# Delta rule on TensorE: another order of the matmuls, output heads at their own rows, gates in one load

## The chip, the core and the metric

One Trainium2 chip, one core. The metric is the device time of one execution in microseconds (us).

## The reference

Two layers over 16 sequences of 512 tokens, 128 features: linear attention and a mixture of experts, then a gated delta rule, attention and a second mixture of experts. The change touches the delta rule alone: 16 heads of 64, with a gate `g`, a rate `b`, and a convolution of four taps over q, k and v.

```python
qkvz = x @ W_in                      # q, k, v, z: 16 heads of 64 each
q, k, v = silu(causal_conv4(qkv));   q = l2norm(q) / 8;  k = l2norm(k)
def step(S, inp):                    # for each of 512 tokens
    S = S * exp(gt)
    pred = einsum('bhk,bhkv->bhv', kt, S)
    S = S + einsum('bhk,bhv->bhkv', kt, (vt - pred) * bt)
    return S, einsum('bhk,bhkv->bhv', qt, S)
y = rmsnorm(y) * norm_w * silu(z)
return y.reshape(B, T, KV) @ W_o     # added to x
```

## The kernel before

Five phases run one after the other; the third, `delta_phase`, holds all edits. It works on chunks of 64 tokens. Two sequences go side by side: sequence 0 on partitions 0 to 63, sequence 1 on 64 to 127 (`rows_of(b)`). Eight pairs of sequences with eight chunks each make 64 steps. The tokens of a chunk depend on each other through a 64x64 triangular matrix for each head, which is inverted in blocks: 16x16 blocks on GpSimd, blocks of 32 by the small matmuls `fourths`, `joined` and `joined_back` on TensorE, blocks of 64 by the matmuls of L1719 (w5) and L1729 (t5).

Each engine runs a program of its own. Its order inside an iteration is written out by hand, semaphores tie the engines together, and all steps are unrolled. An iteration works on several chunks at once: it ends chunk u-1 (`past`), solves chunk u (`now`), prepares chunk u+1 (`then`) and the keys of u+2 (`far`), and filters four blocks of the convolution for later chunks (`conv` 0 to 3).

TensorE's order in an iteration: ks (state against keys, L1601), kkq in two halves (keys against keys and queries, L1591), a transpose of sums, convolution 0 (L1581), fourths (L1617), project_v (L1607) with convolution 1, joined (L1626), convolution 2 and joined_back (L1635) between, w5 (L1719), convolution 3, t5 (L1729), z (L1735), sums of squares (L1650), the solving matmul (L1752), transposes, the state's update (L1781), the state product with the queries (L1601, into d_pa), the output projection (L1790), the output matmul `qk` times `y` (L1805), sums of squares again.

Around it: VectorE multiplies kkq by the decays (`at` L1851, `qk` L1853), filters the convolution (L1836), makes ktok (L1943), adds up o and the state. ScalarE copies between PSUM and SBUF: tt (L1506), w5 (L1497), yT (L1527, L1530), and applies silu (v and z at L1447). GpSimd inverts the 16x16 blocks and takes square roots. SyncE issues every DMA in one order: the eight stores `a_blocks`, the load `ablk` for GpSimd, tokens `hs` and `hn`, gates `gt`, then after the inversion the blocks `ti` and `tt`.

PSUM of the phase: `pa` has four banks, A (0, 1) for convolution blocks, kkq, the state product and the turned output, B (2, 3) for v, z, the turned keys and the output matmul. In this kernel the output rows of the upper eight heads are swapped: sequence 0 stands on partitions 64 to 127 there. So the output matmul goes in turn over both halves of its input rows and both halves of its output rows, while the solving matmul of L1752 keeps lower with lower and upper with upper. The swap needs the extra tokens `hn`, an extra row of gates with the halves exchanged, and three ScalarE instructions each for the square of q and for yT in place of one.

Of the kernel before, what the change touches and what calls it, by code (L numbers as in the profile page):

```python
# [10 lines left out]
P = 128  # L11
# [1002 lines left out]
def delta_phase(nc, x_in, x_out, h_t, gates, running, a_blocks, t_blocks, w_in, conv_t, norm_w, w_o):  # L1014
# [16 lines left out]
    with ExitStack() as ctx:  # L1031
# [19 lines left out]
        hs = sb("hs", [P, 2, TAPS - 1, P])  # L1051
        hn = sb("hn", [P, 2, 3, CH])
        gt = sb("gt", [P, 4, GATES // DH + 1, DH])
# [83 lines left out]

        def tokens_at(u, t, swapped=0):

            if t < TAPS - 1:  # L1140
                return hs[:, u % 2, t, :]
            return hn[:, u % 2, swapped:swapped + 2, :].rearrange("p x t -> p (x t)")
# [75 lines left out]
        def _(sp):  # L1218
# [10 lines left out]
            def load_gates(slot, s):  # L1229
                sp.dma_start(gt[:, slot, 0:GATES // DH, :].rearrange("p a h -> p (a h)"),  # L1230
                             gates[bass.ds(s, 1), :, :].rearrange("o p f -> p (o f)"))\
                  .then_inc(sem(f"gates_loaded{slot}"), 16)
                sp.dma_start(gt[:, slot, GATES // DH, 0:DJ], gates[bass.ds(s, 1), :, DH:DH + DJ].rearrange("o p f -> p (o f)"))\
                  .then_inc(sem(f"gates_loaded{slot}"), 16)
                for b in SEQS:
                    sp.dma_start(gt[rows_of(b), slot, GATES // DH, DJ:DH],
                                 gates[bass.ds(s, 1), rows_of(1 - b), DH + DJ:2 * DH].rearrange("o p f -> p (o f)"))\
                      .then_inc(sem(f"gates_loaded{slot}"), 16)
# [28 lines left out]
            def iteration(p, u):  # L1267
# [13 lines left out]
                if have(p, u + 2):  # L1281
# [3 lines left out]
                    for t in range(TAPS - 1):  # L1285
                        for b in SEQS:
                            sp.dma_start(hs[:, u % 2, t, CH * b:CH * b + CH],
                                         h_t[:, bass.ds(2 * pair + b, 1), c * CH + t:c * CH + t + CH]
                                         .rearrange("d o t -> d (o t)")).then_inc(sem(f"hs_loaded{u % 2}"), 16)
                    for x in range(3):  # L1290
                        sp.dma_start(hn[:, u % 2, x, :],
                                     h_t[:, bass.ds(2 * pair + x % 2, 1), c * CH + TAPS - 1:c * CH + TAPS - 1 + CH]
                                     .rearrange("d o t -> d (o t)")).then_inc(sem(f"hs_loaded{u % 2}"), 16)
# [123 lines left out]
        def _(act):  # L1417
# [9 lines left out]
            def square(u, kind):  # L1427
                n, here = tokens_of(u)
                to, of = sqT[:, kind, :, :].rearrange("p j (b t) -> p j b t", b=2), kq[:, n, :, kind, here, :, :]
# [25 lines left out]
            def iteration(p, u):  # L1455
# [93 lines left out]
        def _(pe):  # L1549
# [46 lines left out]
            def against_state(u, of, to, swapped=False):  # L1596
# [8 lines left out]
            def project_v(u, m, taps):  # L1605
                for t in taps:
                    last = pe.matmul(pa[:, B + m, :], tokens_at(u, t), wv[:, t, cols(m)],  # L1607
                                     start=(t == 0), stop=(t == TAPS - 1))
                if TAPS - 1 in taps:
                    last.then_inc(sem("v_sum"), 1)  # L1610

# [45 lines left out]
            def iteration(p, u):  # L1657
# [9 lines left out]
                if then:  # L1667
# [4 lines left out]
                    kkq(p, u + 1, 0)  # L1672
                    if past:
# [9 lines left out]
                if now:  # L1683
                    hold(sem("ti_loaded"), 16 * 6 * (i + 1))
                    if past:
                        hold(sem("x_used"), i - 1 + X_AHEAD)
                    fourths(u, 0)
                    fourths(u, 1).then_inc(sem("w4_sum"), 1)
                if then:
                    if isinstance(p, int) and not now:  # L1690
                        pe.wait_ge(sem("weights_ready"), 1)
                    hold(sem(f"hs_loaded{(u + 1) % 2}"), 16 * (TAPS * 2 + 1) * ((NCH // 2) * p + (u + 1) // 2 + 1))
# [29 lines left out]
                if cv:  # L1722
                    conv(p, u, 3)
                if now:
# [59 lines left out]
                if now and carried(u):  # L1784
                    hold(sem("yT_ready"), i)
                    against_state(u, queries, pa[:, A:A + 2, :], swapped=True).then_inc(sem("qs"), 1)
                if past:
                    hold(sem("yT_ready"), i)
                    for j in range(DJ):
                        last = pe.matmul(pb[:, 0, 0:D], yT[:, j, :], wo[:, j, :], start=(j == 0), stop=(j == DJ - 1))  # L1790
                    last.then_inc(sem("out_ready"), 1)
                if now:
# [24 lines left out]
        def _(dve):  # L1817
# [40 lines left out]
            def iteration(p, u):  # L1858
# [7 lines left out]
                if far:  # L1866
                    dve.wait_ge(sem(f"gates_loaded{(u + 2) % 4}"), 64 * ((NCH // 4) * p + (u + 2) // 4 + 1))
# [57 lines left out]
                if far:  # L1925
                    dve.wait_ge(sem("k_sums_turned"), n + 1)
                    wait(dve, sem("nr_ready"), n)
                    dve.wait_ge(sem(f"gates_loaded{(u + 2) % 4}"), 64 * ((NCH // 4) * p + (u + 2) // 4 + 1))
# [16 lines left out]
                if now and carried(u):  # L1945
                    dve.wait_ge(sem("qs"), carries(p, u))
                    dve.tensor_tensor(by_group(o[:, :]), by_head(pa[:, A:A + 2, :]),
                                      gt[:, u % 4, GATES // DH, :].rearrange("p (j g) -> p j g", g=2).unsqueeze(3)
# [3 lines left out]
                if now and kept(u):  # L1952
# [12 lines left out]
                if now:  # L1965
                    if carried(u):
                        dve.wait_ge(sem("qs_taken"), carries(p, u))
                    dve.wait_ge(sem("o_sum"), i + 1)
                    if carried(u):
                        last = dve.tensor_tensor(o[:, :], o[:, :], two(pa, B), ALU.add)  # L1970
                    else:
# [735 lines left out]
```

## Time and profile before

| | us |
|---|---|
| runs, median of 3 (lowest to highest) | 4231.2 (4217.25 to 4237.91) |
| profiled execution, its own time | 4257.77 |
| its span from first to last instruction | 4256.0 |
| TensorE matmuls busy | 3447.0 |
| VectorE busy | 2962.8 |
| ScalarE busy | 1981.2 |
| GpSimd busy | 1731.2 |

The busy times are of the profiled execution; matmuls are pipelined, and their ends are modelled. The delta phase's 64 steps lie between 1200 and 3575 us of the span.

### The profile page before, as it was taken

What the parts mean: (1) busy time and instruction counts of PE and PEld (TensorE: products, weight loads), DVE (VectorE), ACT (ScalarE), POOL (GpSimd) and SP (SyncE); (2) the same over time, 40 slices, a digit from 0 to 9 for tenths busy, and PEclk for the clock granted to TensorE, in tenths of its full rate; (3) what the DMA queues carried; (4) which work ended last, traced back from release to release, by engine and by line L of the source; (5) the groups of instructions that cost most, each with busy time, mean ns of one, the idle gap of its engine ahead of it and who ended that gap; (6) DMA issues with size and microseconds to landing.
All of it is one profiled execution on the core that took longest, in us unless ns stands there. A gap on an engine that the chain in (4) does not pass through costs nothing. (4 is left out here: it accounts for less than half of the span.)

```text
span 4256.0 us, 157279 instructions
## 1 busy us (share of the span) xinstructions
PE 3447.0 (81%) x66853; PEld 2400.4 (56%) x66853; DVE 2962.8 (70%) x5641; ACT 1981.2 (47%) x4087; POOL 1731.2 (41%) x2586
## 2 busy tenths in 40 slices
PE   5888888865379999999999999999999984888760
PEld 3555555534256666666666666666666663655530
DVE  4666676734367877777787778777777753588848
ACT  1322222225255555555555555555555532577740
POOL 1333333321046565566555555655556552000001
PEclk8999999975589999999999999999999986899975
DMA  0222222237222222222222222222222221011115
GB/s 28 49 51 52 52 53 47 57 56 82 75 39 50 56 56 52 55 53 53 54 54 53 55 47 55 53 55 55 55 52 55 51 39 60 20 26 29 29 22 156
DMA packets 718793, 222.34 MB, mean 52 GB/s; under 512 B 560849, under 2 KB 691865, under 8 KB 717721
## 3 DMA queue, kind: packets, MB, share of 16 engines
q1 hardware_dynamic: 718104, 212.29, 25.6%
q8 instruction: 538, 8.81, 0.9%
q14 instruction: 151, 1.23, 0.1%
HBM read 157.78 MB, written 54.29 MB: 50 GB/s over the span
## 5 line engine op out<-in xcount | busy, mean ns | idle before, releaser
L1836 DVE SCALAR_TENSOR_TENSOR d_acc<-d_pa,d_cq,d_acc 128x512 f32<-128x512 f32 x576 | 431.4, 749 | 39.2 <-ACT d_acc L1424 23.4
L1607 PE MATMUL d_pa<-d_wv,d_hs 128*128 128x512 f32 x768 | 419.5, 673 | 6.2 <-issue 4.8
L1401 POOL TENSOR_TENSOR d_prod<-d_ablk,d_tblk 128x15 f32<-128x15 f32 (+7 forms) x960 | 342.3, 357 | 183.5 <-DMA d_ablk<-a_blocks 110.7
L1405 POOL TENSOR_TENSOR d_tblk<-d_tblk,d_prod 128x28 f32<-128x28 f32 (+7 forms) x896 | 348.8, 389 | 70.1
L1391 POOL TENSOR_TENSOR d_f<-d_ms,d_mhalf 128x16 f32<-128x16 f32 x64 | 239.3, 3739 | 332.5 <-DVE d_ms L1890 332.5
L1386 POOL TENSOR_TENSOR d_dd<-d_dd,d_allowed 128x1024 f32<-128x1024 f32 x64 | 151.1, 2361 | 427.0 <-DVE d_dd L1869 427.0
L1581 PE MATMUL d_pa<-d_hq,d_wqk 128*128 128x259 f32 x768 | 228.0, 421 | 92.5 <-DVE d_acc L1836 65.6
L1424 ACT ACTIVATE d_acc<-d_pa,d_cq 128x512 f32<-128x512 f32 x192 | 132.0, 687 | 338.9 <-PE d_pa L1581 337.3
L266 POOL TENSOR_TENSOR a_act<-a_act,a_cws 128x512 f32<-128x512 f32 x128 | 160.6, 1269 | 277.6 <-DMA a_cws<-cw_rows 171.1
L1836 DVE SCALAR_TENSOR_TENSOR d_acc<-d_pc,d_cq,d_acc 128x512 f32<-128x512 f32 x192 | 144.2, 751 | 112.1 <-ACT d_acc L1424 107.5
L1383 POOL TENSOR_TENSOR d_nr<-d_n,d_half_power 128x16 f32<-128x16 f32 x64 | 192.3, 3004 | 71.8 <-DVE d_n L1929 71.4
L1607 PEld LDWEIGHTS d_pa<-d_wv,d_hs 128*128 128x128 f32 x768 | 142.2, 205 | 124.4 <-issue 115.8
L1581 PEld LDWEIGHTS d_pa<-d_hq,d_wqk 128*128 128x128 f32 x768 | 137.0, 198 | 126.2 <-issue 109.0
L300 ACT ACTIVATE a_sil<-a_gp 128x512 f32<-128x512 f32 x144 | 86.0, 598 | 262.4 <-PE a_gp L385 262.2
L387 PE MATMUL a_up<-a_bhT,a_wu 128*128 128x512 f32 x288 | 157.2, 628 | 61.8 <-DVE a_act L579 60.7
L2280 PE MATMUL e_xp<-e_w,e_yT 128*128 128x512 f32 x256 | 154.4, 688 | 47.3 <-ACT e_part L2166 47.3
L1442 ACT ACTIVATE d_kq<-d_acc 128x512 f32<-128x512 f32 x256 | 160.0, 625 | 64.3 <-DVE d_acc L1836 62.9
L2446 DVE TENSOR_REDUCE e_moe<-e_part 128x128 f32<-128x1152 f32 x64 | 136.5, 2133 | 64.2 <-ACT e_part L2166 56.6
L2166 ACT ACTIVATE e_part<-e_xp,e_rt 128x128 f32<-128x128 f32 x512 | 143.7, 358 | 67.2 <-PE e_xp L2280 65.9
L458 PE MATMUL a_gp<-a_wd,a_act 128*128 128x128 f32 x1152 | 164.8, 307 | 9.4 <-POOL a_act L266 5.9
L458 PEld LDWEIGHTS a_gp<-a_wd,a_act 128*128 128x128 f32 x1152 | 160.0, 222 | 17.6 <-issue 16.0
L385 PE MATMUL a_gp<-a_bhT,a_wg 128*128 128x512 f32 x288 | 165.2, 656 | 1.7 <-DVE a_xo L710 0.9
(387 smaller groups left out, 8693.7 us busy)
## 6 DMA issues: line engine op xcount, KB each, us to landing
a_cws<-cw_rows SPq DMA_DIRECT2D x32, 1024.0 KB, 10.1
d_dd<-running SPq DMA_DIRECT2D x128, 256.0 KB, 4.3
t_blocks<-d_tblk SPq DMA_DIRECT2D x128, 128.0 KB, 1.7
d_hs<-h_t SPq DMA_DIRECT2D x384, 32.0 KB, 2.8
a_blocks<-d_at SPq DMA_DIRECT2D x512, 16.0 KB, 1.8
d_ablk<-a_blocks SPq DMA_DIRECT2D x64, 128.0 KB
d_tt<-t_blocks SPq DMA_DIRECT2D x512, 16.0 KB
d_hn<-h_t SPq DMA_DIRECT2D x192, 32.0 KB, 2.0
```

The source lines that it names most:

```text
L266: pool.tensor_tensor(act_sb[:, b, :], act_sb[:, b, :], cws[:, m % 2, b, :], ALU.mult)\
L385: pe.matmul(gp[:, :], wg[:, b, :], bhT[:, m % 2, :], start=True, stop=True).then_inc(sem("gate_sum"), 1)
L387: pe.matmul(up[:, :], wu[:, b, :], bhT[:, m % 2, :], start=True, stop=True).then_inc(sem("up_sum"), 1)
L458: last = pe.matmul(gp[:, c * P:(c + 1) * P], act_sb[:, b, c * P:(c + 1) * P], wd[:, b, :], start=(b == 0), stop=(b == NB))
L1383: pool.tensor_tensor(nr[:, :], n4[:, :], half_power[:, :], ALU.pow).then_inc(sem("nr_ready"), 1)
L1391: pool.tensor_tensor(f[:, :], ms[:, :], mhalf[:, :], ALU.pow).then_inc(sem("f_ready"), 1)
L1401: link(pool.tensor_tensor(prod[:, 0:n, 0:s + 1], ablk[:, s, s + 1:SB].unsqueeze(2).to_broadcast([P, n, s + 1]), tblk[:, 0, s, 0:s + 1].uns ...
L1405: link(pool.tensor_tensor(tblk[:, 0, s + 1:SB, 0:s + 1], tblk[:, 0, s + 1:SB, 0:s + 1], prod[:, 0:n, 0:s + 1], ALU.subtract))
L1442: act.activation(kq[:, n, j, kind, :, :, :].rearrange("p c b t -> p b c t"), acc[:, e % 2, :].rearrange("p (b c t) -> p b c t", b=2, t=CH) ...
L1581: last = pe.matmul(raw(e)[:, b, 0:QH], wqk[:, col * P:(col + 1) * P], hq[:, n, b, :], start=True, stop=True)
L1607: last = pe.matmul(pa[:, B + m, :], tokens_at(u, t), wv[:, t, cols(m)], start=(t == 0), stop=(t == TAPS - 1))
L1836: last = dve.scalar_tensor_tensor(out=own, in0=raw(e)[:, :, t:t + QT], scalar=cq[:, t, col:col + 1], in1=own, op0=ALU.mult, op1=ALU.add)
```

## The change

- The output rows of the upper heads are no longer swapped. The output matmul (L1805) goes head by head with `rows_of(b)` on both sides, in two halves of eight heads that each raise `o_sum`; VectorE adds each half on its own and adds the projection's result after that instead of before.
- `hn` and `tokens_at` go; the last tap's tokens are a fourth row of `hs`: eight DMAs in place of nine. The gates come in one DMA in place of four, and the extra row goes.
- The square of q and the copy yT are one ScalarE instruction each in place of three.
- TensorE's order: the fourths stand between the halves of kkq, ahead of convolution 0, in place of behind it; z's first half stands ahead of t5 and its second half behind, in place of both behind; the output projection stands behind the output matmul in place of ahead of it.

```diff
@@ -1048,9 +1048,8 @@
-        hs = sb("hs", [P, 2, TAPS - 1, P])
-        hn = sb("hn", [P, 2, 3, CH])
-        gt = sb("gt", [P, 4, GATES // DH + 1, DH])
+        hs = sb("hs", [P, 2, TAPS, P])
+        gt = sb("gt", [P, 4, GATES // DH, DH])
...
@@ -1227,15 +1220,9 @@
-                sp.dma_start(gt[:, slot, 0:GATES // DH, :].rearrange("p a h -> p (a h)"),
+                sp.dma_start(gt[:, slot, :, :].rearrange("p a h -> p (a h)"),
...
-                sp.dma_start(gt[:, slot, GATES // DH, 0:DJ], gates[bass.ds(s, 1), :, DH:DH + DJ].rearrange("o p f -> p (o f)"))\
-                  .then_inc(sem(f"gates_loaded{slot}"), 16)
-                for b in SEQS:
-                    sp.dma_start(gt[rows_of(b), slot, GATES // DH, DJ:DH],
...
@@ -1282,15 +1269,11 @@
-                    for t in range(TAPS - 1):
+                    for t in range(TAPS):
...
-                    for x in range(3):
-                        sp.dma_start(hn[:, u % 2, x, :],
...
@@ -1426,14 +1409,8 @@
-                if kind == 0:
-                    act.activation(to, of, ACT.Square).then_inc(sem("k_squared"), 1)
-                else:
-                    act.activation(to[:, 0:DJ // 2, :, :], of[:, 0:DJ // 2, :, :], ACT.Square)
-                    for b in SEQS:
-                        last = act.activation(to[:, DJ // 2:DJ, 1 - b, :], of[:, DJ // 2:DJ, b, :], ACT.Square)
-                    last.then_inc(sem("q_squared"), 1)
+                act.activation(sqT[:, kind, :, :].rearrange("p j (b t) -> p j b t", b=2), kq[:, n, :, kind, here, :, :],
+                               ACT.Square).then_inc(sem("k_squared" if kind == 0 else "q_squared"), 1)
...
@@ -1524,11 +1501,8 @@
-                    act.activation(yT[:, 0:DJ // 2, :].rearrange("p j t -> p (j t)"), pa[:, A, :], ACT.Copy)
-                    swapped = pa[:, A + 1, :].rearrange("p (j b t) -> p j b t", b=2, t=CH)
-                    for b in SEQS:
-                        last = act.activation(yT[:, DJ // 2:DJ, CH * b:CH * b + CH], swapped[:, :, 1 - b, :], ACT.Copy)
-                    last.then_inc(sem("yT_ready"), 1)
+                    act.activation(yT[:, :, :].rearrange("p j t -> p (j t)"), two(pa, A), ACT.Copy)\
+                       .then_inc(sem("yT_ready"), 1)
@@ -1593,21 +1567,24 @@
-                            rows = rows_of(1 - b) if swapped and j >= DJ // 2 else rows_of(b)
-                            last = pe.matmul(to[rows, g, j * DHD:(j + 1) * DHD], of(u, pair_of(g), j, b),
+                            last = pe.matmul(to[rows_of(b), g, j * DHD:(j + 1) * DHD], of(u, pair_of(g), j, b),
...
+            def project_z(u, m):
+                return pe.matmul(pa[:, B + m, :], hs[:, u % 2, TAPS - 1, :],
+                                 wz[:, cols(m)], start=True, stop=True)
@@ -1670,6 +1647,13 @@
                     kkq(p, u + 1, 0)
+                if now:
+                    hold(sem("ti_loaded"), 16 * 6 * (i + 1))
+                    if past:
+                        hold(sem("x_used"), i - 1 + X_AHEAD)
+                    fourths(u, 0)
+                    fourths(u, 1).then_inc(sem("w4_sum"), 1)
+                if then:
                     if past:
                         hold(sem("o_ready"), i)
...
@@ -1721,6 +1699,9 @@
                     conv(p, u, 3)
+                if then:
+                    hold(sem("v_taken"), 2 * k + 2)
+                    project_z(u + 1, 0)
...
@@ -1730,11 +1711,7 @@
                 if then:
-                    hold(sem("v_taken"), 2 * k + 2)
-                    for m in HALVES:
-                        last = pe.matmul(pa[:, B + m, :], tokens_at(u + 1, TAPS - 1, swapped=m),
-                                         wz[:, cols(m)], start=True, stop=True)
-                    last.then_inc(sem("z_sum"), 1)
+                    project_z(u + 1, 1).then_inc(sem("z_sum"), 1)
@@ -1797,15 +1769,18 @@
-                    for x in range(HH):
-                        for m in HALVES:
-                            h = HH * m + x
+                    for m in HALVES:
+                        for h in range(HH * m, HH * m + HH):
                             for b in SEQS:
-                                to = rows_of(1 - b) if m else rows_of(b)
-                                last = pe.matmul(pa[to, B + m, x * DHD:(x + 1) * DHD],
+                                last = pe.matmul(pa[rows_of(b), B + m, (h % HH) * DHD:(h % HH + 1) * DHD],
...
-                    last.then_inc(sem("o_sum"), 1)
+                        last.then_inc(sem("o_sum"), 1)
+                if past:
+                    hold(sem("yT_ready"), i)
+                    for j in range(DJ):
+                        last = pe.matmul(pb[:, 0, 0:D], yT[:, j, :], wo[:, j, :], start=(j == 0), stop=(j == DJ - 1))
+                    last.then_inc(sem("out_ready"), 1)
@@ -1957,20 +1932,21 @@
+                if now:
+                    if carried(u):
+                        dve.wait_ge(sem("qs_taken"), carries(p, u))
+                    for m in HALVES:
+                        dve.wait_ge(sem("o_sum"), 2 * i + m + 1)
+                        if carried(u):
+                            last = dve.tensor_tensor(o[:, cols(m)], o[:, cols(m)], pa[:, B + m, :], ALU.add)
+                        else:
+                            last = dve.tensor_copy(o[:, cols(m)], pa[:, B + m, :])
+                    last.then_inc(sem("o_ready"), 1)
                 if past:
...
```

Left out are the waits on `gates_loaded`, the gate row that VectorE reads for the state product, and the old places of what is moved.

## Rows read from the trace of the kernel before

**Rows 1.** The page: busy us (share) xinstructions; one DMA queue: packets, MB, share.

```profile
PE 3447.0 (81%) x66853; PEld 2400.4 (56%) x66853; DVE 2962.8 (70%) x5641; ACT 1981.2 (47%) x4087; POOL 1731.2 (41%) x2586
...
q8 instruction: 538, 8.81, 0.9%
```

**Rows 2.** Windows: length, each engine's busy us, granted clock, DMA share, GB/s.

```profile
2234.20:2275.80 41.60, 37.10 (x951) 26.16 (x954) 29.88 (x41) 20.58 (x35) 23.51 (x37) 0.92 0.28 54
1250.00:3430.00 2180.00, 2019.57 (x54323) 1454.33 (x54320) 1685.55 (x2322) 1215.93 (x2015) 1271.17 (x2086) 0.98 0.29 53
```

**Rows 3.** TensorE's waits, 1250 to 3430 us: total, times, longest.

```profile
PE d_pb L1617 <- issue: 41.4, 25, 2.5
PE d_pb L1729 <- ACT d_w L1497: 28.2, 59, 1.5
PE d_pa L1581 <- DVE d_qk L1853: 20.6, 45, 1.0
...
PE d_pa L1591 <- issue: 19.6, 23, 1.7
```

**Rows 4.** TensorE's timeline, 2236 to 2256: start, us, instructions, [idle <-releaser].

```profile
2244.24 1.25 PE L1591 MATMUL d_pa<-d_kq 64*64 64x128 f32 x34 [1.40 <-issue]
...
2247.14 0.91 PE L1617 MATMUL d_pb<-d_ti,d_at 32*32 32x16 f32 x86
2249.99 0.82 PE L1617 MATMUL d_pb<-d_ti,d_at 32*32 32x16 f32 x42 [1.95 <-issue]
```

**Rows 5.** SyncE's own waits, same stretch and columns as rows 3.

```profile
SPq L1223 <- DVE d_at L1851: 63.3, 32, 3.9
```

**Rows 6.** TensorE's groups, same stretch: count, busy us, mean ns, idle before.

```profile
L1752 PE MATMUL d_pc<-d_r,d_tt 64*64 64x64 f32 x3792 | 123.8, 220 | 0.0
...
L1805 PE MATMUL d_pa<-d_y,d_qk 64*64 64x64 f32 x3840 | 71.1, 221 | 2.0 <-DVE d_ktok L1943 1.9
```

**Rows 7.** Timeline of TensorE, 2200 to 2245 us, columns as in rows 4.

```profile
2210.69 1.26 PE L1617 MATMUL d_pb<-d_ti,d_at 32*32 32x16 f32 x128
2211.97 2.81 PE L1607 MATMUL d_pa<-d_wv,d_hs 128*128 128x512 f32 x6
...
2224.98 1.14 PE L1581 MATMUL d_pa<-d_hq,d_wqk 128*128 128x259 f32 x4
2226.58 1.20 PE L1729 MATMUL d_pb<-d_tt,d_w 32*32 32x32 f32 x64 [0.46 <-ACT d_w L1497]
2227.71 1.98 PE L1735 MATMUL d_pa<-d_wz,d_hn 128*128 128x512 f32 x4
...
2234.22 1.16 PE L1781 MATMUL d_pc<-d_y,d_ktok 64*64 64x64 f32 x64
2235.62 1.16 PE L1601 MATMUL d_pa<-d_state,d_kq 64*64 64x64 f32 x64 [0.24 <-ACT d_yT L1530]
```

**Rows 8.** Timeline of VectorE, 2200 to 2245 us.

```profile
2210.01 0.68 DVE L1853 TENSOR_TENSOR d_qk<-d_dd,d_pa 128x512 f32<-128x512 f32 x1
...
2222.07 2.32 DVE L1836 SCALAR_TENSOR_TENSOR d_acc<-d_pa,d_cq,d_acc 128x512 f32<-128x512 f32 x3
...
2235.52 1.23 DVE L1943 TENSOR_TENSOR d_ktok<-d_pa,d_wr 128x1024 f32<-128x1024 f32 x1 [0.30 <-PE d_pc L1781]
```

**Rows 9.** Timeline of ScalarE, 2200 to 2245 us.

```profile
2227.82 1.19 ACT L1506 ACTIVATE d_tt<-d_pb 32x512 f32<-32x512 f32 x2 [0.30 <-PE d_pb L1729]
2229.73 1.03 ACT L1447 ACTIVATE d_z<-d_pa 128x1024 f32<-128x1024 f32 x1 [0.73 <-PE d_pa L1735]
```

**Rows 10.** Timeline of SyncE's DMA issues, 2205 to 2250 us.

```profile
2235.50 3.97 SPq L1318 DMA_DIRECT2D d_ti<-t_blocks  x6
```

**Rows 11.** Timeline of SyncE's DMA issues ahead of the first step.

```profile
1100.50 0.58 SPq L1230 DMA_DIRECT2D d_gt<-gates  x1
...
1102.73 1.23 SPq L1242 DMA_DIRECT2D d_dd<-running  x2
```

**Rows 12.** Timeline of VectorE, 1095 to 1120 us.

```profile
1114.70 1.23 DVE L1821 TENSOR_TENSOR d_wv<-d_wv,d_r 128x1024 f32<-128x1024 f32 x1 [35.40 <-DMA d_r<-in_conv_t]
```

More of the change, by code:

```diff
@@ L1136, in queries @@
             return kq[rows, n, j, 1, here, b, :]
[L1138 to L1142, printed above, removed]
         def raw(e):
@@ L1229, in load_gates @@
             def load_gates(slot, s):
-                sp.dma_start(gt[:, slot, 0:GATES // DH, :].rearrange("p a h -> p (a h)"),
+                sp.dma_start(gt[:, slot, :, :].rearrange("p a h -> p (a h)"),
                              gates[bass.ds(s, 1), :, :].rearrange("o p f -> p (o f)"))\
                   .then_inc(sem(f"gates_loaded{slot}"), 16)
-                sp.dma_start(gt[:, slot, GATES // DH, 0:DJ], gates[bass.ds(s, 1), :, DH:DH + DJ].rearrange("o p f -> p (o f)"))\
-                  .then_inc(sem(f"gates_loaded{slot}"), 16)
-                for b in SEQS:
-                    sp.dma_start(gt[rows_of(b), slot, GATES // DH, DJ:DH],
-                                 gates[bass.ds(s, 1), rows_of(1 - b), DH + DJ:2 * DH].rearrange("o p f -> p (o f)"))\
-                      .then_inc(sem(f"gates_loaded{slot}"), 16)
             def load_running(slot, s):
@@ L1289, in iteration @@
                                          .rearrange("d o t -> d (o t)")).then_inc(sem(f"hs_loaded{u % 2}"), 16)
-                    for x in range(3):
-                        sp.dma_start(hn[:, u % 2, x, :],
-                                     h_t[:, bass.ds(2 * pair + x % 2, 1), c * CH + TAPS - 1:c * CH + TAPS - 1 + CH]
-                                     .rearrange("d o t -> d (o t)")).then_inc(sem(f"hs_loaded{u % 2}"), 16)
                 if have(p, u) and have(p, u + 3) and (not isinstance(p, int) or i >= 1):
@@ L1594, in kkq, with against_state @@
                 last.then_inc(sem("kkq"), 1)
-            def against_state(u, of, to, swapped=False):
+            def against_state(u, of, to):
                 for j in range(DJ):
@@ L1606, in project_v @@
                 for t in taps:
-                    last = pe.matmul(pa[:, B + m, :], tokens_at(u, t), wv[:, t, cols(m)],
+                    last = pe.matmul(pa[:, B + m, :], hs[:, u % 2, t, :], wv[:, t, cols(m)],
                                      start=(t == 0), stop=(t == TAPS - 1))
@@ L1682, in iteration @@
                     conv(p, u, 0)
[L1683 to L1688, printed above, removed]
                 if then:
@@ L1691, in iteration @@
                         pe.wait_ge(sem("weights_ready"), 1)
-                    hold(sem(f"hs_loaded{(u + 1) % 2}"), 16 * (TAPS * 2 + 1) * ((NCH // 2) * p + (u + 1) // 2 + 1))
+                    hold(sem(f"hs_loaded{(u + 1) % 2}"), 16 * TAPS * 2 * ((NCH // 2) * p + (u + 1) // 2 + 1))
                     hold(sem("qk_read"), 2 * k + 2)
@@ L1785, in iteration @@
                     hold(sem("yT_ready"), i)
[L1786 to L1791, printed above, removed]
+                    against_state(u, queries, pa[:, A:A + 2, :]).then_inc(sem("qs"), 1)
                 if now:
@@ L1866, in iteration @@
                 if far:
-                    dve.wait_ge(sem(f"gates_loaded{(u + 2) % 4}"), 64 * ((NCH // 4) * p + (u + 2) // 4 + 1))
+                    dve.wait_ge(sem(f"gates_loaded{(u + 2) % 4}"), 16 * ((NCH // 4) * p + (u + 2) // 4 + 1))
                     dve.wait_ge(sem(f"running_loaded{u % 2}"), 32 * ((NCH // 2) * p + (u + 2) // 2 + 1))
@@ L1927, in iteration @@
                     wait(dve, sem("nr_ready"), n)
-                    dve.wait_ge(sem(f"gates_loaded{(u + 2) % 4}"), 64 * ((NCH // 4) * p + (u + 2) // 4 + 1))
+                    dve.wait_ge(sem(f"gates_loaded{(u + 2) % 4}"), 16 * ((NCH // 4) * p + (u + 2) // 4 + 1))
                     dve.tensor_scalar(as_heads(n4[:, :]), sums_of_heads(0), L2_EPS, None, ALU.add).then_inc(sem("n4_ready"), 1)
@@ L1947, in iteration @@
                     dve.tensor_tensor(by_group(o[:, :]), by_head(pa[:, A:A + 2, :]),
-                                      gt[:, u % 4, GATES // DH, :].rearrange("p (j g) -> p j g", g=2).unsqueeze(3)
+                                      gt[:, u % 4, 1, :].rearrange("p (j g) -> p j g", g=2).unsqueeze(3)
                                       .to_broadcast([P, DJ, 2, DHD]), ALU.mult).then_inc(sem("qs_taken"), 1)
@@ L1964, in iteration @@
                     dve.tensor_tensor(xo[:, :], xt[:, :], pb[:, 0, 0:D], ALU.add).then_inc(sem("x_used"), 1)
[L1965 to L1971, printed above, removed]
-                        last = dve.tensor_copy(o[:, :], two(pa, B))
-                    last.then_inc(sem("o_ready"), 1)
                 made[part] += links[0]
```

1 line of the change is left out of this document (removed).

## Prediction

> **What bounds the kernel now.** I read the page first, then the stretches of the delta rule by window, then TensorE's waits there, then single steps. TensorE is busy 81% of the span, and its program is long: 66853 matmuls and as many weight loads [rows 1]. All edits lie in the delta phase; from 1250 to 3430 us, 60 of its 64 steps, TensorE is busy 2019.57 of 2180.00 us [rows 2], 36.3 us a step. So a microsecond more on TensorE counts unless a wait that exists today swallows it, and the waits are few [rows 3]: 28.2 us for ScalarE's w5 copy (L1729), 20.6 us for VectorE's qk (L1581), and two rows of "issue", in which nothing that the profile records is late: 41.4 us at the fourths (L1617) and 19.6 us at kkq (L1591).
>
> The "issue" rows are the key. In the step at 2234 us TensorE stops in the middle of kkq and again in the middle of the fourths [rows 4]. Between the two restarts (2244.24 and 2249.99) lie 34 kkq matmuls, one transpose, four of the convolution and 86 fourths: 125, each with its weight load. The queue named instruction moved 538 packets and 8.81 MB, 16 KB each [rows 1]; 133,706 matmuls and weight loads over 538 packets are 248 a packet, that is 124 matmuls. I infer that TensorE's instructions arrive in packets of about 125 matmuls, that the next is fetched while one runs, and that TensorE stops where a packet runs out before the next is there. In that pair the reload took 5.75 us, and the packet itself ran 3.8 us (5.75 less the stop of 1.95). That step took 41.60 us at a granted clock of 0.92; over all 60 steps the clock is 0.98 [rows 2].
>
> A second chain is nearly as long: SyncE issues the block stores, GpSimd inverts, SyncE reloads. Of 60 steps SyncE found its input late in 32 [rows 5]; in the others SyncE itself was late.
>
> **The change, part by part.**
>
> *Output matmul over two quadrants.* The old order cycles through both halves of the rows and both halves of the outputs. The new one keeps lower rows with lower outputs and upper with upper, which is the order that L1752 has today, on the same 64x64 shapes. L1752 takes 123.8 us for 3792 records, L1805 71.1 us for 3840 [rows 6]; per 64 records 2.09 and 1.19. Cost 0.90 us a step, 64 steps: +58. The Trainium skill (TensorE: Matmul & The Clock Gate, Part 3: Packing small matmuls) says that a weight load overlaps running matmuls only if its row group differs. Row groups alternate in both orders, so by that rule the edit is free and the sum 58 lower; rows 6 show the same alternation at 2.09 us, so I follow the row and keep the rule as a rival.
>
> *Output projection behind that matmul.* Its 2 us stood before the output matmul and covered VectorE's ktok, which that matmul waits for (kw_ready). The update ends at 2235.38 [rows 7], ktok runs 2235.52 to 2236.75 [rows 8], and with the hand-over of 0.14 us seen between those two the matmul may start at 2236.89. The state product (1.16 us, L1601) would end at 2236.6 to 2236.8. A wait of 0.1 to 0.3 us in 48 steps: 0 to +14, I take +12. The projection's result is added later on VectorE, by 0.28 us behind the output sum; nothing on TensorE waits for that before the fourths of the next step.
>
> *One ScalarE copy of yT.* The state product idles 0.24 us for three copies [rows 7]. A single 128x1024 copy from PSUM takes 1.03 us (z's, [rows 9]), so perhaps half of it goes: -7 in 56 steps, bounds 0 and -13.
>
> *z split around t5.* z's first half hides the w5 wait: -28. But t5's ScalarE copies, after which the sums of squares may start, were hidden by all of z. t5 ends at 2227.78 [rows 7], the copies end at 2229.01 [rows 9], the hand-over makes that 2229.15; half of z (1.98/2) ends at 2228.77. A new wait of 0.4 to 0.5 us in 62 steps, +30. Net +2, from -28 to +10.
>
> *Fourths between the halves of kkq.* Convolution 0 no longer waits for the first qk: -21. The second half of kkq comes later, so project_v waits for the second qk: VectorE's at and qk (0.68 each [rows 8]) and two hand-overs make 1.6 us, against 1.4 us of TensorE work between (1.14 of it the convolution [rows 7]): 0 to 0.3 us, I take +12. And VectorE is the later one from there on: from the end of its second qk (2210.69) to the end of the third filter (2224.39) it needs 13.70 us [rows 8]; TensorE goes from project_v (2211.97) to convolution 3, which waits for that filter, in 13.01 [rows 7]. Today project_v starts 1.28 us behind the qk, afterwards 0.14: convolution 3 is 0 to 0.7 us early. Half of that in 58 steps: +20. A later second half of kkq also delays the block stores, the inversion and the ti load that the fourths hold. ti is issued from 2235.50 to 2239.47 [rows 10], and the fourths move up by about 2 us against that; the longer step pays for it, and I price it at nothing, which is a risk.
>
> *Instruction packets.* 128 fourths last 1.26 us [rows 7]. Today they follow the whole kkq and convolution 0 and precede project_v's long matmuls. Now ks, half of kkq, all fourths and the other half of kkq stand together. A packet of 125 that begins at kkq runs 1.9 us (32 kkq matmuls at 1.0 [rows 4], 93 fourths at 0.9), one that begins with the fourths 1.25 us, one that begins in the middle of ks 2.15 us. About 150 starting places from the sums of squares to the middle of the fourths have such packets, mean 1.9 us; that is 150/125 = 1.2 a step. A usual reload is near 3.7 us, because packets that run 3.8 us stop in 25 of 60 steps only [rows 3, 4]. So 1.2 x (3.7 - 1.9) = 2.1 us a step where the two rows cost 61.0/60 = 1.0 today: +1.1 in 60 steps, +66. Bounds: 0 if the fetch runs further ahead than I infer; at a reload of 4.6 us, halfway to the 5.75 seen, 3.2 a step, +134. The Trainium skill (Runtime: NRT & Kernel Launch, Instruction fetch mechanics) calls the crossing of such 16 KB blocks mostly hidden; by that the term is nil, and with it the next one. The 61 us of rows 3 speak against it in this kernel.
>
> *Clock.* The mean of 0.98 over 2180 us is 44 us of lost TensorE time [rows 2] beside 61 us of those waits, 0.7 for each microsecond; not every wait is followed by the lower level of 1.2 GHz, so 66 us more waiting cost about 35 (0 to 90).
>
> *Fewer DMAs.* In a step SyncE issues four DMAs fewer, in the stretch before it waits for the inversion anyway [rows 5]: 0. At the start of the phase one load of gates takes from 1100.50 to 1102.73, 0.58 of it for the DMA that stays [rows 11]: four loads, 6.6 us earlier for all that SyncE issues behind, and VectorE waits for just that (35.40 us for d_r [rows 12]): -7. The single square of q ends earlier than anything waits: 0.
>
> **Sum.** 58 + 12 - 7 + 2 - 21 + 12 + 20 + 66 + 35 - 7 = +170. The profiled execution has a span of 4256.0 and a time of 4257.8 us, 26.6 us above the median of the runs, 4231.2. It would come to about 4428; on the runs' scale 4231 + 170, say 4400.
>
> **The rivals.**
>
> (A) The packets cost no more than today: 170 - 66 - 35 = +69, 4300. For it: only 48 such waits in 60 steps today. Against: 125 matmuls between two stops.
>
> (B) The two quadrants are free, because the row groups alternate: 170 - 58 - 12 = +100, 4331. Against it stands L1752's own row.
>
> (C) Faster. VectorE, not TensorE, sets the stretch from the update to project_v: it works without a gap there and releases project_v by its second qk. Then the output matmul and the packets are paid out of waiting, and what stays is z's 28 us, the yT copy and the gates: -42, 4189. It decides if the second qk ends no later behind the update than today. Against: that qk needs the second half of kkq, now behind 128 fourths, and today TensorE waits only 20.6 us in 60 steps there.
>
> (D) Longer reloads, 4.6 us: +134 and about 70 for the clock: +273, 4504.
>
> **Chances.** Forecast 0.60 (4350 to 4450 its own range), A 0.16, B 0.05, C 0.05, D 0.12, about no change 0.02. The shown runs lie within 0.25% of their median, so 0.5% (21 us) is about what can be told from no change. C is faster, the remainder same, all others slower; 4290 to 4490 leaves out C, the upper part of D and a little of A.
>
> **What would show it.** The output matmul at 2.1 us a step; waits for w5 gone, new waits of TensorE for the tt copy, for ktok and for the second qk of 0.1 to 0.5 us a step each; "issue" at the fourths and the second half of kkq up from 61 to about 125 us; a lower mean clock; steps near 38.9 us. I am wrong if "issue" stays, if the fourths wait for ti, or if TensorE waits for convolution filters by more than 0.7 us a step.

## The result and the profile after

The changed kernel takes 4331.2 us (median of 4, 4315.1 to 4340.5), the one before 4224.3 (median of 4): 107 us slower, ratio 1.0254, 95% interval 1.0226 to 1.0283. The prediction said 4400, from 4290 to 4490. The profiled execution took 4336.2 us; the profiled one of before (4257.8) lies some 34 us above the median of its runs, so differences between the two profiles come out smaller than those between medians.

TensorE's waits after, 1250 to 3430 us, the stretch of [rows 3] (total us, times, longest):

```profile
PE d_pb L1594 <- issue: 48.9, 42, 2.3
PE d_pb L1627 <- ACT d_tt L1483: 36.3, 57, 0.8
PE d_pa L1775 <- DVE d_ktok L1918: 23.9, 37, 1.7
PE d_pa L1565 <- issue: 21.1, 15, 1.9
PE d_pa L1580 <- DVE d_qk L1828: 12.4, 33, 0.8
PE d_pb L1612 <- issue: 10.1, 11, 1.9
PE d_pa L1574 <- ACT d_yT L1504: 8.4, 7, 1.2
```

L1594 are now the fourths, L1565 kkq, L1627 the sums of squares, L1775 the output matmul, L1580 project_v, L1612 joined_back, L1574 the state products. Against [rows 3], w5's wait (28.2) and convolution 0's for qk (20.6) are gone, and tt, ktok and the second qk have come. All rows of "issue" in this stretch add up to 91.1 us after and to 77.9 us before; below I call these waits stops. In two kernels of the experiments that are timed like the one before they add up to 66.7 and 62.7 us, so 77.9 is on the high side. The prediction's own sign, the rows of issue at the fourths and kkq up from 61 to about 125 us, did not come: they are 70.0 (48.9 + 21.1).

The same stretch by window (TensorE's busy time, instructions, granted clock, DMA share, GB/s), for [rows 2]:

```profile
1250.00:3430.00 2180.00, 2001.38 (x52003) 0.97 0.26 50
```

Two groups of TensorE there, for [rows 6] (the solving matmul is now L1729):

```profile
L1775 PE MATMUL d_pa<-d_y,d_qk 64*64 64x64 f32 x3648 | 121.2, 219 | 27.6 <-DVE d_ktok L1918 23.9 <-issue 3.6
L1729 PE MATMUL d_pc<-d_r,d_tt 64*64 64x64 f32 x3648 | 118.7, 219 | 0.0
```

The output matmul is as dear as the solving matmul, 2.13 us per 64 records against 1.19. Read alone, this looks like the cause. The experiments show that it isn't.

VectorE's wait at the first tap, for [rows 12], fell from 35.40 to 28.6 us, the earlier loads behind the gates:

```profile
DVE d_wv L1796 <- DMA d_r<-in_conv_t: 40.4, 4, 28.6
```

### The profile page after: what moved, and what is told of

Same layout as the page of the kernel before. It is cut to its first block and busy times, and to the rows that moved or that the text cites. A ratio compares the mean times of both kernels' runs of the same rounds, so it can differ in the third digit from the quotient of the medians.

```text
span 4334.2 us, 156831 instructions
## 1 busy us (share of the span) xinstructions
PE 3509.5 (81%) x66853; PEld 2468.0 (57%) x66853; DVE 2967.2 (68%) x5705; ACT 1961.4 (45%) x3831; POOL 1715.7 (40%) x2586
## 5 line engine op out<-in xcount | busy, mean ns | idle before, releaser
L1580 PE MATMUL d_pa<-d_wv,d_hs 128*128 128x512 f32 x1024 | 526.1, 649 | 17.5 <-DVE d_qk L1828 17.5
L1388 POOL TENSOR_TENSOR d_tblk<-d_tblk,d_prod 128x28 f32<-128x28 f32 (+7 forms) x896 | 337.6, 377 | 70.2
L1580 PEld LDWEIGHTS d_pa<-d_wv,d_hs 128*128 128x128 f32 x1024 | 196.4, 205 | 214.7 <-issue 208.1
L1555 PE MATMUL d_pa<-d_hq,d_wqk 128*128 128x259 f32 x768 | 240.2, 440 | 67.6 <-DVE d_acc L1811 60.2
L1826 DVE TENSOR_TENSOR d_at<-d_dd,d_pa 128x512 f32<-128x512 f32 x128 | 88.0, 688 | 234.6 <-PE d_pa L1565 234.6
L1555 PEld LDWEIGHTS d_pa<-d_hq,d_wqk 128*128 128x128 f32 x768 | 149.5, 216 | 98.0 <-issue 77.4
L1565 PE MATMUL d_pa<-d_kq 64*64 64x128 f32 x4096 | 159.7, 293 | 23.0 <-issue 22.3
L1513 ACT ACTIVATE d_sums<-d_pb 128x128 f32<-128x128 f32 x64 | 17.7, 277 | 341.1 <-PE d_pb L1627 341.1
```

The source lines that it names most:

```text
L1388: link(pool.tensor_tensor(tblk[:, 0, s + 1:SB, 0:s + 1], tblk[:, 0, s + 1:SB, 0:s + 1], prod[:, 0:n, 0:s + 1], ALU.subtract))
L1555: last = pe.matmul(raw(e)[:, b, 0:QH], wqk[:, col * P:(col + 1) * P], hq[:, n, b, :], start=True, stop=True)
L1565: last = pe.matmul(pa[rows_of(b), (B if m else A) + g, (j % 4) * P:(j % 4 + 1) * P] .rearrange("p (a t) -> p a t", a=2), keys(u, pair_of(g ...
L1580: last = pe.matmul(pa[:, B + m, :], hs[:, u % 2, t, :], wv[:, t, cols(m)], start=(t == 0), stop=(t == TAPS - 1))
```

## The experiments

Each kernel was timed against the kernel before on the same chip, whose medians there were 4223.6, 4223.9 and 4216.1 us; "of before" means that ratio with its interval, and us slower are counted from these medians.

### One part of the change at a time

**Two quadrants alone.**

```diff
-                    for x in range(HH):
-                        for m in HALVES:
+                    for m in HALVES:
+                        for x in range(HH):
```

> The kernel before with one edit: the output matmul takes its heads half by half instead of alternately, so that neighbouring instructions reach two quadrants of the array and no longer four. Theory A (the price of two quadrants): the row of the output matmul goes from 71.1 us to about 125 us for the same 3840 instructions (1.19 to about 2.1 us a step), all of it on TensorE's path in a step, so the kernel is 45 to 60 us slower. Theory B (instruction packets): the stream has the same length and order of kinds, so the stops stay as they are and the time within 10 us. Theory C (slack): the output matmul gets longer, but the waits behind it (VectorE's o addition, the next step's state products) swallow it: 0 to 20 us slower.

Measured: 4226.3 us, 1.0007 of before (0.9989 to 1.0026). TensorE's group, its stops and the window:

```profile
L1805 PE MATMUL d_pa<-d_y,d_qk 64*64 64x64 f32 x3840 | 114.7, 221 | 0.0
```

```profile
PE d_pb L1617 <- issue: 32.6, 19, 2.6
...
PE d_pa L1591 <- issue: 3.6, 8, 0.8
```

```profile
1250.00:3430.00 2180.00, 2056.37 (x54786) 0.98 0.28 54
```

The matmul costs 43.6 us more TensorE time than in [rows 6], and the kernel isn't slower. The waits that theory C named did not swallow it. The stops took a good part: all rows of issue fall from 77.9 to 46.9 us, at kkq from 19.6 to 3.6. Against the two like-timed kernels above (66.7 and 62.7 us) the fall is 16 to 20 us, and what makes up the rest of the 43.6 us is not located. The instructions are as many as before, but they are used up more slowly just ahead of the stretch that stops.

**Fourths early alone.**

```diff
                     kkq(p, u + 1, 0)
+                if now:
...
+                    fourths(u, 0)
+                    fourths(u, 1).then_inc(sem("w4_sum"), 1)
+                if then:
...
                     conv(p, u, 0)
-                if now:
...
-                    fourths(u, 0)
-                    fourths(u, 1).then_inc(sem("w4_sum"), 1)
```

> The kernel before with one edit: the block of 32x32 matmuls that makes the fourths (L1617) stands between the two kkq blocks, as in the changed kernel, and no longer behind convolution 0. Theory A: convolution 0 no longer waits for VectorE's read of the kkq sums (20.6 us goes), and a wait of about 12 us comes up at the first value projection instead; with the stops as they were the kernel is within 15 us of before, rather faster. Theory B (packets): the stops grow, as between the two kernels, from 78 us to 95 us, and the kernel is 5 to 20 us slower. Theory C: VectorE gets the second kkq sums 2.1 us later in each step and sets the step's end, which costs 30 us or more.

Measured: 4355.3 us, 1.0317 (1.0286 to 1.0347): 132 us slower, more than the whole change. Theories A and B had this far too low. C's "30 us or more" holds the time, but the waiting isn't where C puts it: project_v waits 3.9 us for qk in the whole stretch. Its waits, the whole stretch and two steps by window, and a piece of the timeline (start, us, instructions, idle before):

```profile
PE d_pb L1617 <- issue: 87.7, 54, 3.0
PE d_pa L1591 <- issue: 30.4, 21, 2.4
...
PE d_pa L1607 <- DVE d_qk L1854: 3.9, 11, 0.5
```

```profile
2883.50:2924.31 40.81, 36.81 (x939) 0.92 0.27 51
3116.74:3152.62 35.88, 33.69 (x939) 1.00 0.28 52
...
1250.00:3430.00 2180.00, 1981.95 (x51784) 0.95 0.27 51
```

```profile
2938.20 1.06 PE L1617 MATMUL d_pb<-d_ti,d_at 32*32 32x16 f32 x105 [0.94 <-issue]
2939.19 0.88 PE L1591 MATMUL d_pa<-d_kq 64*64 64x128 f32 x23
2941.84 0.90 PE L1591 MATMUL d_pa<-d_kq 64*64 64x128 f32 x9 [1.76 <-issue]
2942.67 0.47 PE L1655 MATMUL d_pb<-d_ident,d_sums 128*128 128x128 f32 x1
2942.93 1.94 PE L1581 MATMUL d_pa<-d_hq,d_wqk 128*128 128x259 f32 x4
```

From one restart to the next stop run 105 fourths and 23 kkq matmuls: 128. The restarts lie 3.64 us apart, and the 128 matmuls themselves take 1.9 us. All rows of issue sum to 137.3 us. Behind the stop convolution 0 takes 1.94 us, where a convolution of this shape took 1.14 in [rows 7]. In the step from 2883.50, with stops of 1.91 us in the fourths and 1.06 us in joined_back, the granted clock is 0.92; the step from 3116.74, with one stop of 1.0 us, has a mean clock of 1.00 and is 4.9 us shorter. Over all steps of the kernel before it is the same: the 25 steps whose longest stop is under 0.5 us all have a mean clock of 1.00 and take 34.7 us on average, the 24 with a stop of 1.5 us or more have 0.95 and 38.8 us. So a stop is paid for twice, in waiting and behind it in the clock.

What TensorE waits for at a stop can be read from the trace's DMA records. The stop of 1.76 us above ends at 2941.84; a packet of the queue named instruction had landed at 2940.52, and no other lands between 2936.70 and 2948.54. All 91 stops of 0.5 us or more in this kernel's stretch end 1.2 to 2.0 us behind the landing of such a packet, as do all 48 in the kernel before (1.2 to 1.9) and all 69 in the changed one (1.2 to 1.6). The 74 waits of that length in the changed kernel that the profile puts down to another engine or a DMA end anywhere from 0.0 to 6.5 us behind one. So the packets that the prediction inferred are there, and the stops are waits for them.

**z split alone**, first half ahead of t5.

```diff
+                    hold(sem("v_taken"), 2 * k + 2)
+                    pe.matmul(pa[:, B, :], tokens_at(u + 1, TAPS - 1, swapped=0),
+                              wz[:, cols(0)], start=True, stop=True)
...
                     last.then_inc(sem("t5_sum"), 1)
...
-                    for m in HALVES:
-                        last = pe.matmul(pa[:, B + m, :], tokens_at(u + 1, TAPS - 1, swapped=m),
...
+                    pe.matmul(pa[:, B + 1, :], tokens_at(u + 1, TAPS - 1, swapped=1),
+                              wz[:, cols(1)], start=True, stop=True).then_inc(sem("z_sum"), 1)
```

> The kernel before with one edit: the first half of the z projection stands ahead of the t5 block, the second half behind it, as in the changed kernel. Theory A: the wait of t5 for w5 (28.2 us) goes to nearly nothing, and as much or more comes back as a wait of the matmul with the squares for tt (37.5 us in the changed kernel, none shown in the one before): 0 to 15 us slower. Theory B: no instruction more, stops alike, within 10 us either way. Rival D: the filled wait is a gain, 15 to 28 us faster, and the wait for tt in the changed kernel comes from something else.

Measured: 4225.3 us, 1.0010 (0.9988 to 1.0031). The wait moves from w5 to tt, as theory A had it:

```profile
PE d_pb L1650 <- ACT d_tt L1506: 37.9, 60, 0.7
...
PE d_pb L1733 <- ACT d_w L1497: 0.9, 2, 0.5
```

**Output projection behind alone**, on VectorE too.

```diff
-                    last.then_inc(sem("out_ready"), 1)
...
                     last.then_inc(sem("o_sum"), 1)
+                if past:
+                    hold(sem("yT_ready"), i)
...
+                    last.then_inc(sem("out_ready"), 1)
...
-                    dve.tensor_tensor(xo[:, :], xt[:, :], pb[:, 0, 0:D], ALU.add).then_inc(sem("x_used"), 1)
...
                     last.then_inc(sem("o_ready"), 1)
...
+                    dve.tensor_tensor(xo[:, :], xt[:, :], pb[:, 0, 0:D], ALU.add).then_inc(sem("x_used"), 1)
```

> The kernel before with one edit: the output projection stands behind the output matmul on TensorE, and VectorE's xo addition behind the o addition. Theory A: the output matmul now meets the ktok result before it is there (24.7 us of waits in the changed kernel), which the output projection used to cover: 12 to 25 us slower. Rival E: the o addition comes earlier, so that the next step's second kkq block and the squares find o ready sooner, and this gives back the wait: within 8 us. Theory B: stops alike, within 8 us.

Measured: 4216.3 us, 0.9988 (0.9968 to 1.0009). The wait for ktok comes as theory A had it, and yet nothing is lost; the ranges of rival E and theory B hold the time, and which of them is at work this run does not tell.

```profile
PE d_pa L1800 <- DVE d_ktok L1943: 20.6, 39, 1.7
```

### Undone, combined, halved

**The changed kernel with the fourths back behind convolution 0.**

```diff
                     kkq(p, u + 1, 0)
-                if now:
...
-                    fourths(u, 0)
-                    fourths(u, 1).then_inc(sem("w4_sum"), 1)
...
                     conv(p, u, 0)
+                if now:
...
+                    fourths(u, 0)
+                    fourths(u, 1).then_inc(sem("w4_sum"), 1)
```

> The changed kernel with one edit undone: the fourths stand behind convolution 0 again. Theory P (TensorE's instructions come in packets, and the stretch from the state products to the end of kkq is used up faster than packets arrive once the fourths stand in it): stops (rows of issue) fall from about 100 us in the whole phase to 75 us or less, the granted clock rises to 0.98, and the time is within 15 us of the kernel before, 4210 to 4240. Theory A (the costs of the prediction add up: two quadrants 58, ktok 23, tt 10): only the fourths' own share goes, and the time stays above 4290.

Measured: 4231.2 us, 1.0008 (0.9991 to 1.0025). The whole loss goes with this one block.

```profile
PE d_pb L1627 <- ACT d_tt L1483: 37.8, 60, 0.7
PE d_pa L1774 <- DVE d_ktok L1917: 25.1, 40, 1.7
...
PE d_pb L1594 <- issue: 13.9, 9, 1.9
```

```profile
1250.00:3430.00 2180.00, 2049.58 (x54656) 0.99 0.27 52
```

The waits for tt and ktok stand as in the changed kernel and the output matmul still goes over two quadrants; all rows of issue sum to 29.7 us.

This pair gives the block's own price with all other edits in. Between the solving matmuls of the same 60 steps the changed kernel takes 112 us more (2285.6 against 2173.6): 65 us more stops (96.3 against 30.9), and 53 us more TensorE time for the same 54556 recorded matmuls, at a clock of 0.97 against 0.99; other waits are 4 us less.

**Fourths early and two quadrants**: the first two diffs at once.

> The kernel before with two edits at once: the fourths between the kkq blocks (alone 132 us slower) and the output matmul over two quadrants (alone no change in time, 44 us more TensorE work). Theory P: the slower output matmul lets packets catch up ahead of the dense stretch, so its 55 us of work is paid for in fewer stops: within 20 us of the fourths alone, 4335 to 4375. Theory A: with no slack left, the 55 us add to the 132 us: 4395 to 4420.

Measured: 4331.9 us, 1.0244 (1.0221 to 1.0267), the time of the changed kernel. Against the kernel with the fourths alone (1.0286 to 1.0347) the dearer output matmul does not add 55 us; it takes 23 off. Rows of issue sum to 104.4 us in place of 137.3.

```profile
PE d_pb L1617 <- issue: 65.0, 51, 2.8
PE d_pa L1591 <- issue: 27.7, 17, 2.4
```

**Half the fourths early.**

```diff
                     kkq(p, u + 1, 0)
...
+                    fourths(u, 0)
...
                     conv(p, u, 0)
...
-                    fourths(u, 0)
                     fourths(u, 1).then_inc(sem("w4_sum"), 1)
```

> The kernel before with one edit: only the first half of the fourths stands between the kkq blocks, the second half stays behind convolution 0. Theory P: the dense stretch grows by half as many instructions (64 of the 128 matmuls), so the loss is a part of the 132 us: 20 to 90 us slower, issue between 78 and 150 us. Rival G (what hurts is not the number of instructions but that the second kkq block and VectorE's reads come later, or that w4 comes earlier): with w4's sum released at its old place the loss goes to nothing, within 10 us, or stays at 100 us or more.

Measured: 4232.5 us, 1.0019 (1.0002 to 1.0036): 8 us. Theory P's size missed; rival G's first reading has this time. Stops sum to 85.7 us. The loss is far from proportional to the early instructions. This run alone leaves open whether their number or w4's release decides; the next ones bear on it.

**Fourths between the taps of the value projection.**

```diff
-                    fourths(u, 0)
-                    fourths(u, 1).then_inc(sem("w4_sum"), 1)
...
-                    project_v(u + 1, 0, range(TAPS))
+                    project_v(u + 1, 0, (0, 1))
...
+                    fourths(u, 0)
+                    fourths(u, 1).then_inc(sem("w4_sum"), 1)
...
+                    project_v(u + 1, 0, (2, 3))
```

> The kernel before with one edit: the fourths stand in the middle of the first value projection (two taps ahead of them, two behind), where long matmuls of 128x512 leave the instruction supply much time. Theory P: the stops at the fourths (41.4 us) go almost wholly and those of the whole phase fall to 50 us or less; VectorE gets the fourths 2.7 us later and has that much slack in most steps: 5 to 50 us faster than before. Rival F (VectorE's chain sets the step): VectorE's filters come later by what the fourths are late, and TensorE waits for them: 20 to 80 us slower, with new waits of TensorE for w4 or for convolution filters.

Measured: 4223.6 us, 0.9995 (0.9979 to 1.0011). Neither range holds the time, and both theories saw half of it: stops fall to 51.9 us, and convolutions now wait for VectorE's filters, which stand behind w4 in VectorE's program.

```profile
PE d_pa L1581 <- DVE d_acc L1838: 34.4, 81, 0.6
PE d_pb L1617 <- issue: 21.6, 23, 1.5
```

### Instructions added, nothing moved

```diff
                     fourths(u, 0)
+                    fourths(u, 0)
```

> The kernel before, nothing moved, but the first half of the fourths is issued twice in a row (the same values into the same place), so that 64 more small matmuls a step stand at the end of the dense stretch. By their duration (0.65 us a step) they cost 42 us. Theory P: they also use up half a packet more ahead of the long matmuls, so stops grow at the fourths: 42 us and 30 to 90 us more, 4295 to 4355. Rival G (the loss came from moving data earlier or later, not from the number of instructions): 42 us or less, 4225 to 4270.

Measured: 4388.1 us, 1.0419 (1.0394 to 1.0443): 172 us for 42 us of work.

```diff
                     joined(0)
+                    joined(0)
```

> The kernel before, nothing moved, but the first half of the joined block is issued twice in a row: as many more small matmuls of the same size a step (64, 0.70 us, 45 us in all) as in the other padded kernel, here between the long matmuls of the value projection. Theory P: the packets have time there, the stops grow little: 45 us or less, 4235 to 4275, and at least 30 us faster than the kernel padded at the fourths. Rival G: the two padded kernels take the same time within 15 us.

Measured: 4336.1 us, 1.0287 (1.0254 to 1.0321): 120 us for 45 us of work. The stops of the first and of the second kernel:

```profile
PE d_pb L1617 <- issue: 98.2, 50, 2.6
```

```profile
PE d_pb L1617 <- issue: 34.9, 19, 2.9
...
PE d_pb L1626 <- issue: 25.5, 25, 2.2
```

The padding also weighs a packet: the queue of instructions moves 570 packets in either kernel where it moved 538 [rows 1]. The 4096 matmuls more, each with its weight load, fill 32 packets more, 128 matmuls each.

```profile
q8 instruction: 570, 9.34, 0.9%
```

Rival G falls: in the first kernel nothing is moved and nothing comes earlier, and it loses more than any other. Theory P has the order right (the place at the fourths is 52 us dearer) and both sizes too low: the place that I called sparse gets 25 stops of its own at L1626. 64 more matmuls are half a packet in every step wherever they stand. In the second kernel the profiles place the loss: over the same 60 steps it takes 92 us more than the one before (2290.0 against 2197.9), 70 of them TensorE time, of which some 42 are the added work and the rest goes with a clock of 0.96 against 0.97, and 18 stops. The other 28 us of the 120 are about what the profiled execution of the kernel before lies above its median.

### Versions that beat both

The kernel before with the fourths in two parts, and with o's transposes ahead of the keys' besides:

```diff
+                    fourths(u, 0)
                     conv(p, u, 0)
...
-                    fourths(u, 0)
-                    fourths(u, 1).then_inc(sem("w4_sum"), 1)
...
-                    project_v(u + 1, 0, range(TAPS))
+                    project_v(u + 1, 0, (0,))
+                    fourths(u, 1).then_inc(sem("w4_sum"), 1)
+                    project_v(u + 1, 0, (1, 2, 3))
...
+                    last.then_inc(sem("o_turned"), 1)
...
                     turn_keys(u + 2).then_inc(sem("k_turned"), 1)
...
-                    last.then_inc(sem("o_turned"), 1)
```

> A version meant to be faster: the kernel before with the fourths taken apart (first half ahead of convolution 0, where TensorE waits 20.6 us for qk; second half behind the first tap of the value projection), and the transposes of o ahead of those of the keys, so that the copy of yT (22.7 us of waits) is covered by them. Theory P: the qk and yT waits go (40 us), the stops stay near 75 us since the dense stretch is cut twice: 4180 to 4205. If the stops grow instead because TensorE no longer waits for anything else, the time stays at 4215 to 4235.

Measured: 4193.6 us, 0.9946 (0.9929 to 0.9964). The waits for yT are down from 20.0 to 4.6 us, and stops sum to 54.0. The gain is 0.5%, clear of its interval; the two edits in it were not timed apart.

The changed kernel with the fourths and transposes at these places, and besides the projection ahead of the output matmul again (VectorE's addition with it) and z whole behind t5:

```diff
-                    project_z(u + 1, 0)
...
                     last.then_inc(sem("t5_sum"), 1)
...
+                    project_z(u + 1, 0)
                     project_z(u + 1, 1).then_inc(sem("z_sum"), 1)
...
+                    last.then_inc(sem("out_ready"), 1)
...
                         last.then_inc(sem("o_sum"), 1)
...
-                    last.then_inc(sem("out_ready"), 1)
```

> A version meant to be faster: the changed kernel with the fourths taken apart in the same way, the transposes of o ahead of those of the keys, the output projection ahead of the output matmul again, and z whole behind t5. It keeps the two quadrants, the single copy of yT, the gates in one load. Theory P: of the waits left in the kernel with the fourths put back (tt 39, ktok 27, qk 20, yT 14 us) most go, w5's 30 us come back, and the two-quadrant matmul goes on giving the packets time: 4170 to 4205. If the packets are then the bound, 4210 to 4235.

Measured: 4184.0 us, 0.9916 (0.9891 to 0.9941), the fastest here, about 145 us under the changed kernel. What it waits for now:

```profile
PE d_pb L1594 <- DMA d_ti<-t_blocks: 36.7, 22, 3.8
PE d_pb L1709 <- ACT d_w L1474: 29.2, 61, 1.5
PE d_pb L1594 <- issue: 9.9, 18, 1.0
```

Stops are down to 29.1 us at a clock of 0.99, and the inversion's chain through SyncE, which the prediction named as the second one, comes last in 22 steps.

## Why the prediction came out as it did

The direction held and the time lies in the range. The size was 69 us too high, most of it by one term; the other misses largely cancel, so that the total comes this near is in part luck.

- **Output matmul, +58.** This step failed. The row was foreseen rightly (2.13 us per 64 records), but the sum added it to the stops as if they were independent. Alone it costs nothing measurable, behind early fourths it gives 23 us back: work ahead of a stretch that waits for instructions is time for the next packet. By the Trainium skill (TensorE: Matmul & The Clock Gate, Part 3: Packing small matmuls) a weight load overlaps running matmuls only if its row group differs. The row groups alternate in both orders and the rows still show 2.13 against 1.19, so that condition alone does not make the edit free; the time comes out free for another reason. So rival B has the measured time (4331) and not the mechanism.
- **Fourths, packets and clock.** -21 +12 +20 +66 +35 = +112 in the sum; the edit alone measures +132. The parts are further off than the total. Over the same 60 steps, against the kernel with z split, which is timed like the one before, stops rise by 75 us (145.8 against 70.9), and TensorE needs 78 us more for the same matmuls, at a clock of 0.94 against 0.98, where 35 were taken. Convolution 3's wait for the filter (+20) did not come, and project_v's wait for qk is 3.9 us where 12 were taken. The packets are right: 128 matmuls where 125 were inferred. The reload of 3.7 us is right for this kernel, where the restarts of 18 neighbouring stops lie 3.36 to 4.44 us apart, median 3.72; in the kernel before, 12 lie 4.31 to 6.10 apart. With all other edits in, the block costs 65 us of stops and 53 us of slower matmuls, near the +66 and above the +35. But these other edits had taken 48 us of stops away first (77.9 to 29.7) and brought the clock from 0.98 to 0.99, and this about pays for their own +58 and +12; so the changed kernel stands only 13 us of stops above the one before. The Trainium skill (Runtime: NRT & Kernel Launch, Instruction fetch mechanics) calls the crossing of 16 KB instruction blocks mostly hidden. The stops here, 77.9 us before and 137.3 with the fourths early, were not.
- **Projection behind, +12.** The wait is there, 23.9 us; its cost is not (0.9988 alone).
- **z, +2.** Right in kind: 28.2 us of w5 for 36.3 us of tt, 8 us more in the rows, 1.0010 alone.
- **yT, -7.** The state product's 20.0 us of waits for it became 8.4.
- **Gates, -7.** 6.8 us by the first tap's wait. The last two were not timed alone; all but the fourths together are within the measurement (1.0008).
- **ti, nothing.** Right for this change: no row of TensorE's waits after names it.

One reading of the prediction is off without consequence: the lowest shown run, 4217.25, lies 0.33% below the median, not within 0.25%.

Why half the fourths early cost 8 us and all of them 132 can be counted, though only after the fact. Take the stops out of the time and count TensorE's matmuls in the fullest 3.64 us of each step: the median over the steps is 165 in the kernel before, 180 with half the fourths early, 224 with all of them, 198 and 197 in the two padded kernels and 228 in the changed one. The nine kernels within 1% of the one before have 156 to 183, the five that lose 2.4% or more 197 to 228. This sorts the kernels and not the sizes of their losses, and no further kernel was made to test it. A direct removal of the stops wasn't tried: no edit changes how packets are fetched.

## What to carry to other kernels

Where TensorE stops with nothing late, look whether the stops end behind the landing of an instruction packet, and count instructions over each few microseconds before you move a block of small matmuls. The two fastest orders here split the block and put its halves next to longer matmuls; the slow ones put it next to other small ones, or added to it. Costs ahead of such a stretch need not add to it; here they were paid out of the stops, so measure edits together as well as alone. A wait that a new order creates can cost less than its row shows.

## What the runs showed of the hardware

The same 64 output instructions take 1.19 us when neighbours reach four quadrants and 1.9 to 2.1 when they reach two, without a change in the kernel's time (1.0007). TensorE's instructions come in packets of 16 KB with 128 matmuls and their weight loads (32 packets more for 4096 more), and TensorE starts again 1.2 to 2.0 us behind the landing of one after each of its longer stops (91 of 91 in the kernel that stops most). 64 more matmul records a step, 0.65 to 0.70 us of work, cost 2.7 and 1.9 us a step (172 and 120 us over 64). The steps of the kernel before without a stop of 0.5 us ran at a clock of 1.00, those with a stop of 1.5 us or more at 0.95 on average.
